# Two score passes on 64-row tiles of TensorE, with the causal mask left as a 128-row matmul

## What was changed

Even heads stand on partitions 0 to 63 of the stacks and odd heads on 64 to 127, each with 48 rows and the maximum's rows right behind them, and without zero rows. The stacks have two sets, for even and odd sequences. A maximum matmul of head t and the exponential matmul of head t-7, which lie on opposite halves and have as many columns, are issued next to each other, and the mask matmul of the first follows behind the second. The value matmuls move behind the first fill of both passes. The heads are taken in another order (head_at), for which the output projection's weights are loaded in eight pieces, and the loop over the middle sequences is unrolled.

```diff
+def head_at(n):
+
+    return 8 * (n // 8) + 4 * (n % 2) + n % 8 // 2
...
-        q_stack = work[:, 0:NH * T // 2].bitcast(F16).rearrange("p (h n) -> p h n", h=NH)
-        k_stack = work[:, NH * T // 2:NH * T].bitcast(F16).rearrange("p (h n) -> p h n", h=NH)
+        stacks = work[:].bitcast(F16).rearrange("p (s a h n) -> p s a h n", s=2, a=2, h=NH // 2)
+        q_stack, k_stack = stacks[:, :, 0], stacks[:, :, 1]
...
-        sp.dma_start(wproj_sb[:], env["w_proj"].rearrange("(k p) n -> p k n", p=P)).then_inc(rows_loaded, 16)
+        w_proj = env["w_proj"].rearrange("(k h d) n -> h d k n", k=KC, d=HD)
+        for n in range(8):
+            sp.dma_start(wproj_sb[HD * n:HD * n + HD], w_proj[head_at(n)]).then_inc(rows_loaded, 16)
...
-    M_ROW = 96
...
+    M_ROW = KROWS
+    HALF = 64
...
+    EXP_PARTS = (((0, 0),), ((0, 1), (3 * P, 3)), ((0, 2),))
...
-        for b in (0, 1, 2):
-            body(b, **flags(b))
-        with eng.Fori(3, B - 1) as b:
-            body(b, cur=True, prev=True, nxt=True, prev2=True)
-        for b in (B - 1, B, B + 1):
+        for b in range(B + 2):
...
-        def all_heads(row):
-            return row[:].rearrange("r (o n) -> r o n", o=1).broadcast_to([row.shape[0], NH, T])
-        sp.dma_start(k_stack[M_ROW:M_ROW + 2], all_heads(unit)).then_inc(unit_loaded, 16)
-        for stack in (q_stack, k_stack):
-            for row in range(KROWS, M_ROW, 16):
-                sp.dma_start(stack[row:row + 16], all_heads(no_row)).then_inc(unit_loaded, 16)
-        sp.wait_ge(unit_loaded, 16 * 7)
+        for s in range(2):
+            for u in range(2):
+                row = HALF * u + M_ROW
+                sp.dma_start(k_stack[row:row + 2, s],
+                             unit[:].rearrange("r (o n) -> r o n", o=1).broadcast_to([2, NH // 2, T])).then_inc(unit_loaded, 16)
+        sp.wait_ge(unit_loaded, 16 * 4)
 
     def load_stack(sp, n, g):
 
-        at_least(sp, exp_ready, FILLS * (NH * (n - 1) + 4 * (g + 1)))
-        c = 2 * (g // 2)
-        part = slice(64 * (g % 2), 64 * (g % 2) + 64)
-        hs = slice(4 * g, 4 * g + 4)
+        at_least(sp, exp_ready, FILLS * (NH * (n - 2) + 8 * (g // 2) + 8))
+        c, u, s = 2 * (g // 2), g % 2, n % 2
+        part = slice(HALF * u, HALF * u + HALF)
+        hs = slice(4 * (g // 2), 4 * (g // 2) + 4)
         q, k = split_qk[n, c, part], split_qk[n, c + 1, part]
         k_hi, k_lo = (k[:, a, :].rearrange("(h d) n -> d h n", d=HD) for a in range(2))
-        sp.dma_start(q_stack[0:2 * HD, hs, :], q.rearrange("(h d) a n -> (d a) h n", d=HD)).then_inc(stack_in[g], 16)
-        sp.dma_start(q_stack[2 * HD:KROWS, hs, :], q[:, 0, :].rearrange("(h d) n -> d h n", d=HD)).then_inc(stack_in[g], 16)
-        sp.dma_start(k_stack[0:2 * HD:2, hs, :], k_hi).then_inc(stack_in[g], 16)
-        sp.dma_start(k_stack[1:2 * HD:2, hs, :], k_hi).then_inc(stack_in[g], 16)
-        sp.dma_start(k_stack[2 * HD:KROWS, hs, :], k_lo).then_inc(stack_in[g], 16)
+        r, landed = HALF * u, stack_in[s][g]
+        sp.dma_start(q_stack[r:r + 2 * HD, s, hs, :], q.rearrange("(h d) a n -> (d a) h n", d=HD)).then_inc(landed, 16)
+        sp.dma_start(q_stack[r + 2 * HD:r + KROWS, s, hs, :], q[:, 0, :].rearrange("(h d) n -> d h n", d=HD)).then_inc(landed, 16)
+        sp.dma_start(k_stack[r:r + 2 * HD:2, s, hs, :], k_hi).then_inc(landed, 16)
+        sp.dma_start(k_stack[r + 1:r + 2 * HD:2, s, hs, :], k_hi).then_inc(landed, 16)
+        sp.dma_start(k_stack[r + 2 * HD:r + KROWS, s, hs, :], k_lo).then_inc(landed, 16)
...
-                    sp.dma_start(q_stack[M_ROW + a:M_ROW + a + 1, 4 * g:4 * g + 4, :],
-                                 m_rows[4 * a:4 * a + 4, g % 2, :]).then_inc(m_in[g], 16)
+                    for u in range(2):
+                        row = HALF * u + M_ROW + a
+                        sp.dma_start(q_stack[row:row + 1, b % 2, 2 * g:2 * g + 2, :],
+                                     m_rows[4 * a + u:4 * a + 4:2, g % 2, :]).then_inc(m_in[g], 16)
 
             def body(b, cur, prev, nxt, prev2):
                 for t in range(NH):
                     if t % 4 == 1 and (it := at(t, ROWS_LAG + 1, b, cur, prev)):
                         load_m(it[0], it[1] // 4)
-                    if t in (3, 7) and cur and prev:
-                        load_stack(sp, b, 2 + t // 4)
-                    if t in (11, 15) and nxt:
-                        load_stack(sp, b + 1, t // 4 - 2)
+                    if t in (3, 5, 7, 9) and nxt:
+                        load_stack(sp, b + 1, (t - 3) // 2)
...
-            def masked_scores(h, bank, col, i):
-
+            def stack_of(b, h, rows):
+                u = HALF * (h % 2)
+                return tuple(stack[u:u + rows, b % 2, h // 2] for stack in (q_stack, k_stack))
+
+            def scores_for_max(b, h, i, bank, col):
                 n = (i + 1) * P
-                t_.matmul(psum[:, bank, col:col + n], q_stack[0:M_ROW, h, i * P:n], k_stack[0:M_ROW, h, 0:n], start=True, stop=False)
-                return t_.matmul(psum[:, bank, col + n - P:col + n], ident_b[:], mask_b[:], start=False, stop=True)
-
-            def scores_for_max(b, h, c):
-
-                if h % 4 == 0 and c == 0:
-                    pe.wait_ge(stack_in[h // 4], 5 * 16 * (b + 1))
-                at_least(pe, max_free, FILLS * (NH * b + h) + c - 2)
-                for col, i in MAX_PARTS[c]:
-                    last = masked_scores(h, MAX_BANK + c, col, i)
-                last.then_inc(max_ready, 1)
-
-            def scores_for_exp(b, h, c):
-
-                if h % 4 == 0 and c == 0:
-                    pe.wait_ge(m_in[h // 4], 2 * 16 * (b + 1))
-                at_least(pe, exp_done, FILLS * (NH * b + h) + c - 1)
-                for col, j in (((0, 0),), ((0, 1), (3 * P, 3)), ((0, 2),))[c]:
-                    last = t_.matmul(psum[:, EXP_BANK + (FILLS * h + c) % 2, col:col + T - j * P],
-                                     k_stack[0:M_ROW + 2, h, j * P:(j + 1) * P], q_stack[0:M_ROW + 2, h, j * P:T],
-                                     start=True, stop=True)
-                last.then_inc(exp_ready, 1)
+                q, k = stack_of(b, h, M_ROW)
+                t_.matmul(psum[:, bank, col:col + n], q[:, i * P:n], k[:, 0:n], start=True, stop=False)
+
+            def causal_mask(i, bank, col):
+                end = col + (i + 1) * P
+                return t_.matmul(psum[:, bank, end - P:end], ident_b[:], mask_b[:], start=False, stop=True)
+
+            def scores_for_exp(b, h, j, bank, col):
+                q, k = stack_of(b, h, M_ROW + 2)
+                return t_.matmul(psum[:, bank, col:col + T - j * P], k[:, j * P:(j + 1) * P], q[:, j * P:T],
+                                 start=True, stop=True)
+
+            def scores(c, now, then):
+
+                if now:
+                    b, h = now
+                    if h % 8 == 0 and c == 0:
+                        for g in (2 * (h // 8), 2 * (h // 8) + 1):
+                            pe.wait_ge(stack_in[b % 2][g], 5 * 16 * (b // 2 + 1))
+                    at_least(pe, max_free, FILLS * (NH * b + h) + c - 2)
+                if then:
+                    b_e, h_e = then
+                    if h_e % 4 == 0 and c == 0:
+                        pe.wait_ge(m_in[h_e // 4], 4 * 16 * (b_e + 1))
+                for n in range(len(MAX_PARTS[c])):
+                    if now:
+                        col, i = MAX_PARTS[c][n]
+                        scores_for_max(b, h, i, MAX_BANK + c, col)
+                    if then:
+                        if n == 0:
+                            at_least(pe, exp_done, FILLS * (NH * b_e + h_e) + c - 1)
+                        col_e, j = EXP_PARTS[c][n]
+                        last_e = scores_for_exp(b_e, h_e, j, EXP_BANK + (FILLS * h_e + c) % 2, col_e)
+                        if n == len(EXP_PARTS[c]) - 1:
+                            last_e.then_inc(exp_ready, 1)
+                    if now:
+                        last = causal_mask(i, MAX_BANK + c, col)
+                        if n == len(MAX_PARTS[c]) - 1:
+                            last.then_inc(max_ready, 1)
...
-                    last = t_.matmul(psum[32 * i:32 * i + 32, O_BANK, j * P:T], v_aug[:, j, 4 * g + i, :],
+                    last = t_.matmul(psum[32 * i:32 * i + 32, O_BANK, j * P:T], v_aug[:, j, head_at(4 * g + i), :],
...
-                        if cur:
-                            scores_for_max(b, t, c)
+                        scores(c, (b, t) if cur else None, exp)
                         if c == 0 and (it := at(t, PV_LAG, b, cur, prev)):
                             values(it[0], it[1] // 4, it[1] % 4)
-                        if exp:
-                            scores_for_exp(*exp, c)
                         if c == 1:
                             other(t, b, cur, prev, prev2)
```

More of the change, by code:

```diff
@@ L94, in build @@
         unit = sb("unit", [2, T], F16)
-        no_row = sb("no_row", [16, T], F16)
         minus_half = sb("minus_half", [P, TT])
```

(18 more changed lines are left out.)

## What the kernel has to compute

```python
xn = layernorm(x)
# attention
q, k, v = split(xn @ w_qkv)                     # (8, 16 heads, 512, 16)
scores = (q @ k.T) / 4, masked causally
s = layernorm(softmax(scores) @ v @ w_proj + b_proj + xn) * gamma + beta
# experts: each token goes to the expert with the largest gate
y = (gelu(xn @ w1[e]) @ w2[e]) * top
g = silu(layernorm(y) * gamma2 + beta2)
out = x + s * g
```

## Where the time went without the edit

| | |
|---|---|
| time, median of 3 runs | 668.06 us (667.95 to 669.18) |
| profiled execution: time / span | 667.22 us / 665.5 us |
| mean granted TensorE clock | 0.973 |
| busy: TensorE / weight loads | 605.9 us (91%) / 378.7 us (57%) |
| busy: VectorE / ScalarE / GpSimd | 490.8 (74%) / 385.0 (58%) / 379.8 (57%) |
| chain that ended last, by engine | TensorE 46%, GpSimd 18%, issue 11%, ScalarE 9%, VectorE 6%, DMA 6% |
| in that chain, the transfer that fills the padding rows | 1% |
| maximum pass (line 982), 512 matmuls | 142.8 us, mean 307 ns |
| mask (line 983), 512 matmuls | 100.7 us, mean 222 ns |
| exponential pass (line 1000), 512 matmuls | 133.0 us, mean 302 ns |

### Profiler output for the unedited kernel

The page is one execution under the profiler, slowest core; times in us unless marked ns, Lnnn a source line. Parts: engine busy times, 40 slices in busy tenths (PEclk is TensorE's granted clock), DMA queues, the critical chain, the costliest instruction groups (busy, mean ns, idle before and its releaser), DMA issues.

```text
span 665.5 us, 15563 instructions
## 1 busy us (share of the span) xinstructions
PE 605.9 (91%) x4350; PEld 378.7 (57%) x4351; DVE 490.8 (74%) x1223; ACT 385.0 (58%) x785; POOL 379.8 (57%) x699
## 2 busy tenths in 40 slices
PE   3899997779999999969999999999999999999962
PEld 2685442769888888824445555455455554554521
DVE  5746644137788888798786988898888888888625
ACT  2674333323333333228787797886977968869751
POOL 5440775158888888843323564555654745556563
PEclk9999999789999999969999999999999999999987
DMA  8999999665222222111212313222223222330203
GB/s 260 293 323 282 288 341 358 142 116 153 64 63 63 71 66 68 41 40 43 64 47 67 104 54 99 78 88 84 76 96 103 68 91 75 101 92 22 88 10 126
DMA packets 61658, 78.34 MB, mean 118 GB/s; under 512 B 8850, under 2 KB 49714, under 8 KB 61618
## 3 DMA queue, kind: packets, MB, share of 16 engines
q1 hardware_dynamic: 58354, 68.92, 34.6%
q0 software_dynamic: 3264, 8.94, 4.2%
HBM read 44.59 MB, written 31.36 MB: 114 GB/s over the span
## 4 chain that ended last, share of the span: by engine, by line
PE 46%; POOL 18%; issue 11%; ACT 9%; DVE 6%; DMA 6%; SPq 2%; POOLq 1%; DVEq 0%; ACTq 0%
PE psum L1015 11%; PE psum L1000 10%; PE psum L982 7%; ACT region L1097 6%; POOL sorted_x L408 5%; PE psum L1052 4%; POOL factor L673 4%; POOL ends L683 3%; PE psum L325 3%; POOL factor L677 3%; PE psum L983 3%; DMA XN<-in_x 2%; PE psum L1034 2%; DVE mx L1153 2%; DMA work<-no_row 1%
## 5 line engine op out<-in xcount | busy, mean ns | idle before, releaser
L1097 ACT ACTIVATE region<-psum,scales 128x512 f32<-128x512 f32 (+1 forms) x384 | 220.5, 615 | 67.4 <-PE psum L1000 63.5
L1153 DVE TENSOR_REDUCE mx<-psum 128x1 f32<-128x512 f32 (+3 forms) x512 | 225.3, 482 | 44.1 <-PE psum L983 39.8
L1253 POOL TENSOR_SCALAR_AFFINE_SELECT region<-region 128x384 f32<-128x384 f32 x128 | 68.0, 531 | 159.6 <-ACT region L1097 159.6
L982 PE MATMUL psum<-work 96*128 96x512 f16 (+3 forms) x512 | 142.8, 307 | 6.4 <-DVE mx L1153 6.1
L1000 PE MATMUL psum<-work 98*128 98x512 f16 (+3 forms) x512 | 133.0, 302 | 5.6 <-ACT region L1097 3.4
L983 PE MATMUL psum<-mask_b,ident_b 128*128 128x128 bf16 x512 | 100.7, 222 | 0.0
L1015 PE MATMUL psum<-region,v_aug 128*32 128x512 f32 (+3 forms) x1024 | 96.3, 449 | 2.3 <-POOL region L1255 2.0
L1000 PEld LDWEIGHTS psum<-work 98*128 98x128 f16 x512 | 44.5, 97 | 82.0 <-ACT region L1097 73.8
L726 PE MATMUL psum<-region,ends 128*128 x312 | 74.6, 382 | 0.6 <-issue 0.3
L755 ACT ACTIVATE ends<-ends 128x256 f32<-128x256 f32 x39 | 16.3, 417 | 99.3 <-POOL ends L685 99.3
L982 PEld LDWEIGHTS psum<-work 96*128 96x128 f16 x512 | 50.5, 99 | 28.6 <-DVE mx L1153 11.5
(11 more groups left out here) (142 smaller groups left out, 997.9 us busy)
## 6 DMA issues: line engine op xcount, KB each, us to landing
region<-in_w SPq DMA_DIRECT2D x16, 512.0 KB, 7.2
split_qk<-work SPq DMA_DIRECT2D x32, 256.0 KB, 8.8
work<-split_qk SPq DMA_DIRECT2D x128, 64.0 KB, 2.3
sorted_x<-ends SPq DMA_DIRECT2D x10, 514.0 KB, 6.5
sorted_g<-ends SPq DMA_DIRECT2D x39, 128.0 KB, 1.7
ends<-sorted_x SPq DMA_DIRECT2D x35, 128.5 KB, 2.1
v_all<-work SPq DMA_DIRECT2D x8, 512.0 KB, 5.7
work<-split_qk SPq DMA_DIRECT2D x32, 128.0 KB, 2.4
```

Of the source, the lines that this page charges most:

```text
L982: t_.matmul(psum[:, bank, col:col + n], q_stack[0:M_ROW, h, i * P:n], k_stack[0:M_ROW, h, 0:n], start=True, stop=False)
L1097: a.activation(probs[:, slot, c * T:c * T + n], psum[:, EXP_BANK + (FILLS * h + c) % 2, 0:n], ACT.Exp, scale=scales[:, 2:3]).then_inc(exp_ ...
L1153: last = v.tensor_reduce(mx[:, i, h:h + 1], psum[:, MAX_BANK + c, col:col + (i + 1) * P], axis=AX_X, op=ALU.max)
L1253: g_.affine_select(out=three, in_=three, compare_op=ALU.is_ge, fill=0.0, base=0, pattern=[[0, 3], [1, P]], channel_multiplier=-1)
```

## Forecast, written ahead of the run

The prediction took TensorE to bound the attention stage: 668 us plus 26 to 38 for tile changes less pair savings, minus 6 for padding fills, gives 688 to 700. It forecast 690 us, 8 times in 10 between 650 and 722.

## On the chip

New time over old: 1.121, so slower.

The changed kernel takes 748.13 us (747.07 to 750.06) against 668.0 us: 1.121 times as long, with a 95% interval of 1.116 to 1.126. The profiled execution has a span of 748.3 us; its mean granted clock is 0.861, before it was 0.973.

A forecast was written before the change was run, and what follows sets the result against it.

The forecast's parts named there:

- TensorE is the bound, at a granted clock of 1.00: Attention stage: TensorE busy 59.38 of 60 us at full clock, so changing its instruction stream moves the end directly.
- The two passes run side by side, worth 0.55 us a head: Score passes of a head: 64-row tiles on opposite partition halves overlap, saving 1280 columns, 70 us over 128 heads.
- Seven new changes of the tile shape, at 0.095 us each: Mask matmuls over 128 rows between 64-row pairs: seven newly paid tile-shape changes cost 0.67 us a head.
- The further 0.02 to 0.05 us for the second tile of a pair: Paired score matmuls: perhaps 0.02 to 0.05 us more a pair because the second tile starts behind the first.
- +0.2 to +0.3 us a head: Attention stage, net: about 0.75 to 0.85 us added against 0.55 saved a head, 26 to 38 us in all.
- The filling of the padding rows leaves the critical chain, about 6 us: Padding-row fills: they leave the chain that ended last, where they had 1%, saving about 6 us.

## Review

### Why the prediction was wrong

The prediction was 690 us, between 650 and 722; measured were 748.13. The direction was right, and so was the mechanism it priced, new changes of the tile shape that cost more than the pairs save; but this makes only about 28 of the 80 us. The larger part comes from one step that failed.

- *TensorE is the bound, at a granted clock of 1.00.* The first half held (59.61 of 60 us busy after). The second was the step that failed: every price was read at full clock and summed as if the clock would stay. It did not. In the steady part of the attention stage the changed kernel ran 150 us at half clock, in seven stretches, and 34 us at its start. By the head steps this costs about 56 of the 80 us and is the larger part of the loss: 127 steps take 422.0 us, and would take 366.4 at the 2.885 us that they have at full clock.
- *The two passes run side by side, worth 0.55 us a head.* Right: paired matmuls start within 0.01 us of each other where neither has to wait, and 512 columns of both together take what one took.
- *Seven new changes of the tile shape, at 0.095 us each.* Right: 0.32 us from a 512-column pair to the mask instead of 0.22, 0.16 from the mask to the next pair instead of 0.06. With nothing changed but the maximum pass cut to its 48 rows of data, which puts eight such changes into each head and pairs nothing, the step at full clock went from 2.66 to 3.41 us. The further 0.02 to 0.05 us for the second tile of a pair, which no row had shown, were not there.
- *+0.2 to +0.3 us a head.* At full clock it was +0.22, in part by luck: the 0.02 to 0.05 us that the sum added for each pair did not come, and another term, not foreseen, came in their place. With the value matmuls moved ahead of the first pair again the step is 2.80 us, so changes less pairs make 0.13; the remaining 0.09 go with the new order, which the prediction did not price. The new order alone, put into the kernel before, cost 15 us (682.1 against 667.2 us); its steps got longer mainly at every fourth place (1.7 of 2.0 us a sequence), where an exponential waits for value matmuls that now stand behind a pair and its mask.
- *The filling of the padding rows leaves the critical chain, about 6 us.* Near: the first 512-column maximum matmul starts between 277.1 and 277.6 us in the kernels without these fills and between 279.5 and 282.4 in those with them, 2 to 5 us earlier. That these fills are what moved it was not run by itself.

The main cause is the mask that stayed at 128 rows between 64-row pairs. With the mask on 64-row tiles, half of it left out and all else as changed, the kernel took 675.15 us: 73 of the 80 us are gone, part of them the direct price of the changes and the larger part the clock, whose falls after the first stretch shrink to at most 6.8 us. The first stretch at half, at the start of the stage, stays at 30.7 us, against 10.2 in the kernel before.

What lets the clock fall is shown in part. Moving the value matmuls ahead took ScalarE's wait for them away and brought 38 us back (710.09 us), with three falls between the first stretch and the last head step instead of seven. All ten of these falls, seven in the changed kernel and three with the value matmuls moved, began 0.25 to 1.5 us after the start of a pair whose exponential matmul came 0.69 us late in the first kernel and 0.42 us late in the second; but seven pairs just as late passed without a fall, and in two of the changed kernel's seven falls the idle time that the profile gives TensorE begins only just after the fall. Lateness alone is not enough either: with only the new order put into the kernel before, TensorE waited for ScalarE 32 times, up to 0.5 us, and the clock stayed at 1.00 for 355 us. Nor are the changes enough by themselves: eight of them a head without pairs left a full clock alone for 341 us, and for 372 us in the new order. Pairs with the masks on 64 rows, though TensorE waited up to 0.83 us in them, gave only falls of 3.4 to 6.8 us after the first stretch. Falls of over 20 us came, after the first stretch, only where pairs, changes and late matmuls stood together. Which late pair brings the clock down stays open, and what is said here of the clock rests on one traced execution of each kernel.

### What to carry to other kernels

A row-tiled pair saves its columns once and pays for two changes of shape where a full-row matmul stands between pairs: here 0.20 us, as much as some 460 columns at 0.22 us for 512. Count the changes in a step before tiling, and do not trim zero rows if that brings a second shape into the stream (803.81 us instead of 667.2). Moving the matmul in between to the same tile shape took the loss away here, but with that and the value matmuls moved ahead the kernel was no faster than before (667.42 us). Ask of a sum made at full clock whether the new stream will keep it: read the granted clock of the result first.

### What had not been expected of the hardware

- A TensorE that the profile shows as busy without a gap can be held at half clock: in the kernel with only the 48-row maximum pass it was busy 60.00 of 60 us at 0.50, and stayed at half for 143 us; then it ran at 1.00 for 341 us with the same steps.
- The first stretch at half is longer in every kernel whose maximum pass has 48 rows (30.7 to 143 us) than in the two with 96 rows (10.2 us in both).
- A change of shape costs nearly as much at half clock: the 512-column pair to the mask takes 0.54 us, of which the columns are 0.43, as at half clock in the kernel before, where no shape changes (from 295.94 to 296.37 us). That is 0.11 us instead of 0.10, so the price is not a number of engine cycles that doubles with the clock.
- Making TensorE faster made it wait, and with 64-row masks and the value matmuls first each of its six waits of 0.83 us came with a fall of 6.8 us: the step at full clock fell from 2.66 to 2.48 us and the time did not move (667.42 us).
